# Reordering the steps of a software-pipelined mixture-of-experts layer on one core

## The chip, the cores and the metric

The kernel runs on one core of a Trainium2 chip. The metric is the device time of one execution in microseconds, the median of several runs. Engines: PE is TensorE, DVE is VectorE, ACT is ScalarE, POOL is GpSimd, SP is SyncE, which only issues transfers here.

## What is computed

Four transformer blocks follow each other on 16 batches of 256 tokens with 128 channels; each batch also has 1601 context rows with 128 channels and one conditioning vector. Blocks 0, 2 and 3 are attention blocks with 16 heads of 8 channels (self attention, cross attention over the context, an MLP). Block 1, which the change touches, is a mixture of three experts:

```python
nx = _layer_norm(x, ln_gamma, ln_beta)
q, k, v = nx @ Wq, bank @ Wk, bank @ Wv            # bank: the 1601 context rows
weights = softmax(einsum('bth,bph->btp', q, k) * H ** -0.5)
evidence = einsum('btp,bph->bth', weights, v)
combined = concatenate([nx, evidence, anchor], axis=-1)
router_probs = softmax(combined @ router_W + router_b)
h = silu(einsum('btc,ecr->bter', combined, e_w1) + e_b1)
routed = sum((einsum('bter,erh->bteh', h, e_w2) + e_b2) * router_probs[..., None], axis=-2)
g = sigmoid(silu(combined @ gate_w1 + gate_b1) @ gate_w2 + gate_b2)
return x + g * (routed @ out_w + out_b)
```

## The kernel before

The program runs four parts one after another: the modulation columns, an attention phase for block 0 (tiles pa_...), the expert layer (tiles moe_...), and an attention phase for blocks 2 and 3 (pb_...). The change lies in the expert layer alone.

The expert layer works on one batch at a time per step, with up to four batches in flight. Tokens are handled in two halves of 128 (qt 0 and 1), the 1601 context rows in 13 tiles of 128 (the last has 65), grouped in fours: groups 0 to 3, of which group 3 is the single short tile. All data is float32. Each step is a token with a name, arguments and a batch, and the steps are these:

- ln: mean and variance on DVE (L1451, L1454), normalisation on POOL (L1468). xt: PE turns the normalised tokens (L1955), ACT copies them with gain and bias (L1840). qk: PE multiplies them by the folded Wq Wk' (L1962), ACT copies.
- c g: PE turns group g of the context (L1968); ACT copies even groups (L1830), DVE odd ones (L1732), into ct. SP stores ct for a later block.
- s qt: PE makes the scores of half qt against all of ct, in four chunks of 400 keys (L1948), in four score banks of their own; DVE takes each chunk's maximum (L1739) and the negated overall maximum (L1741, L1743).
- x qt: ACT takes the exponentials of half qt, four chunks with sums (L1858).
- dn: DVE sums, takes reciprocals and builds two diagonal matrices (L1748, L1750, L1753). rb: PE spreads these over partitions (L1979), ACT copies.
- p qt g: PE turns group g of the exponentials of half qt (L1975); ACT copies even groups, DVE odd ones (L1606, L1608).
- pc: PE multiplies probabilities by context, 13 tiles (L1986); DVE scales (L1761). ev: PE multiplies by Wv (L1989), ACT copies: the evidence.
- r: PE makes router logits (L1994), DVE adds the bias, takes the maximum and subtracts it (L1769, L1772, L1774). ScalarE's exponential of them (L1877) and DVE's division (L1782 to L1786) belong to the step h 1.
- h e: PE makes the hidden block of expert e (L2000); ACT scales with bias (L1888) and takes tanh (L1891); DVE finishes the silu (L1796). g1: the same for the gate (L2003, L1883, L1885, L1792).
- e qt: PE makes all three experts' outputs of a half (L2008, L2011); DVE weighs and adds them (L1814, L1816). rt: PE turns the sum (L2021), ACT copies.
- g2: gate's second product (L2014, L2016), ACT's tanh (L1895), POOL (L1919). o: output product (L2024, L2026), DVE multiplies by the gate (L1823), POOL adds x (L1923), SP stores.

What sets the order is one list, `plan` in `expert_stages` (L1430). An entry is a name, a batch offset, and arguments: ("c", 2, 0) is group 0 of the context of batch b + 2. The list is repeated for b = -3 to 15, entries with a batch outside 0 to 15 being dropped. Every engine walks the same sequence and executes the steps that are its own, in that order; semaphores join the engines. The steps with a PE product, but for s, write to a ring of four banks of PSUM in turn, in the order of the sequence:

```python
                if k in RING:
                    N = nu[k, arg, n]
                    dst = ubank[N % RING_U]
                    wait(pe, u_free[N % RING_U], N // RING_U)
```

so a product waits until the product four ring steps before it has been moved out by ACT or DVE. Other waits that matter: s 0 waits for the copies of qk and of all four groups c; dn waits for all exponentials of its batch; DVE's r step stands in the sequence's order behind or ahead of dn; ACT's h 1 waits for DVE's r; ACT's scaling for h e waits for DVE's product of the step before it (one buffer hz); o waits for rt's copy; ev for DVE's scaling of pc.

Of the kernel before, what the change touches and what calls it, by code (L numbers as in the profile page):

```python
# [1428 lines left out]

def expert_stages(nb, groups):  # L1430

    plan = [("p", 1, 0, 2), ("p", 1, 0, 3), ("h", 0, 1), ("c", 2, 0), ("c", 2, 1), ("h", 0, 2), ("p", 1, 1, 0), ("rb", 1),
# [3 lines left out]
    out = []  # L1436
    for b in range(-3, nb):
        for tok in plan:
            n = b + tok[1]
            if 0 <= n < nb:  # L1440
                out.append((tok[0], tok[2:], n))
            if tok[0] == "ln" and b in (0, 1, nb - 3):
                out.append((("lw", "lb")[b] if b < 2 else "nx", (), 0))
    return out
# [52 lines left out]
def expert_layer(nc, kept, spec, w, x_src, x_dst, ctx_d, ctx_t_d, cols_d, rows_d, nb):  # L1497
# [7 lines left out]
    RING_U = 4  # L1505
    BIAS_ROWS = 96
    PROG = expert_stages(nb, len(TG))
    RING = ("lb", "xt", "qk", "c", "p", "rb", "pc", "ev", "r", "h", "g1", "e", "g2", "rt", "o")
    nu = {}
# [597 lines left out]
```

## Time and profile before

| | |
|---|---|
| median of 3 runs | 4965.72 us (4962.93 to 4966.64) |
| the profiled execution | 4966.64 us, span 4964.8 us, mean granted clock 0.976 |
| TensorE (PE) busy | 4562.5 us, 92% of the span |
| VectorE (DVE) busy | 4001.0 us, 81% |
| ScalarE (ACT) busy | 3561.7 us, 72% |
| GpSimd (POOL) busy | 1632.4 us, 33% |
| HBM | 86.98 MB read, 26.11 MB written |

Times in the rows are from the start of the span. A merged row gives the start, the duration from the first start to the last end, and a count. A float32 product is two matmul instructions of which each overlaps the next, so what a product costs in a full TensorE is the distance from its start to the next one's, not its duration. In the trace the clock is given as a share of 2.4 GHz: 1.00 is 2.4 GHz, 0.50 is 1.2 GHz.

### The profile page before, as it was taken

How to read it: one execution, taken by the hardware profiler on the slowest of the kernel's cores; microseconds unless marked ns; L12 is line 12 of the kernel's file. 1: busy time of each engine (PE TensorE's matmuls, PEld its weight loads, DVE VectorE, ACT ScalarE, POOL GpSimd, SP SyncE). 2: the span in 40 equal slices, each digit the busy share in tenths (PEclk: the TensorE clock that was granted, in tenths of full speed). 3: DMA queues.
4: the chain of work that ended last, by engine and by line, in shares of the span. 5: the costliest groups of instructions: out<-in, count | busy, mean ns of one | idle time of the engine just before them, and what ended most of it. 6: DMA issues, size and time to landing. Idle time of an engine off the chain costs nothing.

```text
span 4964.8 us, 122440 instructions
## 1 busy us (share of the span) xinstructions
PE 4562.5 (92%) x47748; PEld 2139.9 (43%) x47748; DVE 4001.0 (81%) x8750; ACT 3561.7 (72%) x4867; POOL 1632.4 (33%) x2319
## 2 busy tenths in 40 slices
PE   5799999999999799968999999999999999999997
PEld 2344444444443488833333444434334443333333
DVE  5698998998888355548888888888898888888885
ACT  2378788788787455526777788787777777777776
POOL 4344444444342111133332423324233232333321
PEclk9799999999999899979999999999999999999999
DMA  2211221221211222211121222221212121212110
GB/s 69 70 56 51 73 57 51 73 57 50 67 40 30 71 66 75 63 54 58 46 72 52 64 63 56 73 57 52 74 49 71 49 60 48 67 36 68 39 56 8
DMA packets 347979, 284.41 MB, mean 57 GB/s; under 512 B 52775, under 2 KB 303866, under 8 KB 347404
## 3 DMA queue, kind: packets, MB, share of 16 engines
q1 hardware_dynamic: 339048, 273.29, 19.2%
q8 instruction: 381, 6.24, 0.5%
q10 hardware_dynamic: 8356, 3.29, 0.3%
q14 instruction: 194, 1.59, 0.1%
HBM read 86.98 MB, written 26.11 MB: 23 GB/s over the span
## 4 chain that ended last, share of the span: by engine, by line
PE 42%; ACT 5%; DVE 4%; issue 4%; SPq 1%; ACTq 0%; POOL 0%; DMA 0%; POOLq 0%; DVEq 0%
PE pb_obank L1158 15%; PE pb_dbank L1171 9%; PE pb_aunit L1134 7%; ACT pb_probs L949 4%; DVE pb_c_maxs L846 4%; PE pb_aunit L1208 2%; PE pb_aunit L1218 2%; PE pb_dbank L1233 1%; PE pb_aunit L1259 1%; PE pb_aunit L1253 1%; PE pb_aunit L1243 1%; PE pb_aunit L1188 1%; PE pb_aunit L1142 1%; PE pb_aunit L1197 1%; PE pb_aunit L1179 0%
## 5 line engine op out<-in xcount | busy, mean ns | idle before, releaser
L846 DVE TENSOR_REDUCE pb_c_maxs<-pb_dbank 128x1 f32<-128x512 f32 (+1 forms) x3584 | 2046.5, 627 | 348.6 <-PE pb_dbank L1171 331.2
L949 ACT ACTIVATE pb_probs<-pb_aunit 128x1024 f32<-128x1024 f32 (+1 forms) x1792 | 1750.9, 1025 | 266.0 <-PE pb_aunit L1134 212.6
L846 DVE TENSOR_REDUCE pa_c_maxs<-pa_dbank 128x1 f32<-128x512 f32 (+1 forms) x1792 | 1024.8, 626 | 143.1 <-PE pa_dbank L1171 132.0
L949 ACT ACTIVATE pa_probs<-pa_aunit 128x1024 f32<-128x1024 f32 (+1 forms) x960 | 937.9, 1024 | 178.6 <-PE pa_aunit L1134 156.0
L1158 PE MATMUL pb_obank<-pb_probs,kept_vaug 128*9 128x256 f32 x13312 | 948.1, 382 | 2.1 <-ACT pb_probs L949 0.7
L1171 PE MATMUL pb_dbank<-kept_kst,kept_qst 62*128 62x512 bf16 (+1 forms) x4096 | 751.1, 341 | 40.6 <-DVE pb_c_maxs L846 32.7
L1134 PE MATMUL pb_aunit<-kept_qst,kept_kst 64*128 64x256 bf16 x6144 | 574.8, 273 | 103.2 <-ACT pb_probs L949 68.0
L1171 PEld LDWEIGHTS pb_dbank<-kept_kst,kept_qst 62*128 62x128 bf16 x4096 | 230.8, 93 | 557.7 <-DVE pb_c_maxs L846 397.0
L1158 PE MATMUL pa_obank<-pa_probs,kept_vaug 128*9 128x256 f32 x6656 | 468.6, 381 | 1.3 <-ACT pa_probs L949 0.8
L1171 PE MATMUL pa_dbank<-kept_kst,kept_qst 62*128 62x512 bf16 (+1 forms) x2048 | 390.7, 342 | 16.7 <-DVE pa_c_maxs L846 12.3
L1134 PEld LDWEIGHTS pb_aunit<-kept_qst,kept_kst 64*128 64x128 bf16 x6144 | 233.3, 95 | 400.7 <-ACT pb_probs L949 168.8
L1158 PEld LDWEIGHTS pb_obank<-pb_probs,kept_vaug 128*9 128x9 f32 x13312 | 243.5, 89 | 365.7 <-issue 210.3
L1134 PE MATMUL pa_aunit<-kept_qst,kept_kst 64*128 64x256 bf16 x3072 | 283.2, 272 | 36.1 <-ACT pa_probs L949 19.0
L1171 PEld LDWEIGHTS pa_dbank<-kept_kst,kept_qst 62*128 62x128 bf16 x2048 | 117.6, 93 | 277.9 <-DVE pa_c_maxs L846 183.9
L846 DVE TENSOR_REDUCE pa_z_maxs<-pa_dbank 128x2 f32<-128x512 f32 x256 | 163.9, 684 | 72.5 <-PE pa_dbank L1171 72.4
L1158 PEld LDWEIGHTS pa_obank<-pa_probs,kept_vaug 128*9 128x9 f32 x6656 | 124.2, 89 | 181.0 <-issue 105.3
L1134 PEld LDWEIGHTS pa_aunit<-kept_qst,kept_kst 64*128 64x128 bf16 x3072 | 122.9, 95 | 167.0 <-ACT pa_probs L949 70.9
L1082 POOL CAST kept_keys<-kept_keys 128x1024 bf16<-128x1024 f32 x96 | 81.9, 853 | 321.5 <-ACT kept_keys L992 321.5
L846 DVE TENSOR_REDUCE pb_z_maxs<-pb_dbank 128x2 f32<-128x512 f32 x256 | 164.7, 686 | 16.9 <-PE pb_dbank L1171 15.2
L1084 POOL TENSOR_TENSOR kept_keys<-kept_keys 128x1024 f32<-128x1024 f32 x96 | 164.1, 1709 | 7.7
L1088 POOL TENSOR_TENSOR kept_keys<-kept_keys 128x1024 bf16<-128x1024 f32 x96 | 153.9, 1603 | 7.7
L1858 ACT ACTIVATE moe_pr<-moe_bank_s,moe_nm 128x400 f32<-128x400 f32 (+1 forms) x128 | 74.3, 598 | 92.0 <-DVE moe_nm L1743 92.0
(526 smaller groups left out, 6048.3 us busy)
## 6 DMA issues: line engine op xcount, KB each, us to landing
kept_kst<-kept_keys SPq DMA_DIRECT2D x576, 200.1 KB
kept_cin<-in_ctx SPq DMA_DIRECT2D x37, 768.0 KB
context_turned<-moe_ct SPq DMA_DIRECT2D x16, 800.5 KB, 3.6
kept_qst<-pb_c_qsp SPq DMA_DIRECT2D x360, 32.0 KB
kept_turned<-context_turned SPq DMA_DIRECT2D x16, 400.5 KB
kept_turned<-context_turned SPq DMA_DIRECT2D x16, 400.0 KB
pa_z_kst<-pa_z_ksp SPq DMA_DIRECT2D x192, 32.0 KB
pb_z_qst<-pb_z_qsp SPq DMA_DIRECT2D x192, 32.0 KB
```

Source lines behind the costliest of these rows:

```text
L846: dve.tensor_reduce(dst, dbank[N % RING_D][:, 0:cnt * width].rearrange("p (s c) -> p s c", s=cnt), AX.X, ALU.max).then_inc(d_free, 1)
L949: act.activation(probs[u % RING_P][0:rows].rearrange("p a i q -> p (a i q)"), src[0:rows, :], ACT.Exp, scale=HD ** -0.5).then_inc(a_free, 1)
L1082: pool.tensor_copy(s.ksp[:, 0, part], s.kf[:, part]).then_inc(s.k_hi, 1)
L1084: pool.tensor_tensor(s.kf[:, part], s.kf[:, part], s.ksp[:, 0, part], ALU.subtract).then_inc(s.k_r, 1)
L1088: ins = pool.tensor_tensor(s.ksp[:, 2, part], s.kf[:, part], s.ksp[:, 1, part], ALU.subtract)
L1134: ins = pe.matmul(dst[:, par * 512 + h * NQ:par * 512 + (h + 1) * NQ], s.kst[b2][lo:lo + ROWS, pair, t * P:(t + 1) * P], s.qst[b2][lo:lo + ...
L1142: ins = pe.matmul(dst[0:s.last, par * 512 + pp * NQ:par * 512 + (pp + 1) * NQ], s.kst[b2][lo:lo + ROWS, 2 * q + pp, (s.kt - 1) * P:s.keys] ...
L1158: ins = pe.matmul(obank[32 * h4:32 * h4 + HD + 1, half * NQ:(half + 1) * NQ], s.vaug[i % 2][:, t, 4 * q + h4, :], src, start=(t == 0), sto ...
L1171: ins = pe.matmul(dbank[nd[tok, s.key, i, par] % RING_D][:, col:col + width], s.qst[b2][lo:lo + MAX_ROW, p, qt * P:(qt + 1) * P], s.kst[b2 ...
L1208: ins = pe.matmul(dst[:, at - t0 * P:at - t0 * P + width], w.wkp[:], src[:, at:at + width], start=True, stop=True)
L1218: ins = pe.matmul(dst[0:rows, (t - t0) * P:(t - t0 + 1) * P], (s.srct if s.has_ctx else s.xmt)[:, t * P:t * P + rows], w.wv[:], start=True ...
L1858: act.activation(pr[n % 2][qt][:, at:at + width], sbank[c][:, 0:width], ACT.Exp, bias=nm[:, qt:qt + 1], scale=SCALE, accum_out=sums[n % 2] ...
```

## The change

The list is rewritten. It has the same 33 entries, with some batch offsets changed because the list now begins elsewhere in the cycle (an entry of batch offset 3 at the end of the old list is one of offset 2 at the start of the new one), and an order that differs in the places below.

```diff
 def expert_stages(nb, groups):
 
-    plan = [("p", 1, 0, 2), ("p", 1, 0, 3), ("h", 0, 1), ("c", 2, 0), ("c", 2, 1), ("h", 0, 2), ("p", 1, 1, 0), ("rb", 1),
-            ("p", 1, 1, 1), ("g1", 0), ("c", 2, 2), ("p", 1, 1, 2), ("c", 2, 3), ("e", 0, 0), ("p", 1, 1, 3), ("e", 0, 1),
-            ("x", 2, 0), ("s", 2, 0), ("g2", 0), ("ln", 3), ("pc", 1), ("s", 2, 1), ("rt", 0), ("xt", 3), ("p", 2, 0, 0),
-            ("ev", 1), ("p", 2, 0, 1), ("qk", 3), ("x", 2, 1), ("o", 0), ("r", 1), ("dn", 2), ("h", 1, 0)]
+    plan = [("xt", 2), ("p", 1, 0, 0), ("h", 0, 0), ("qk", 2), ("x", 1, 1), ("p", 1, 0, 1), ("dn", 1), ("r", 0), ("h", 0, 1),
+            ("c", 2, 0), ("p", 1, 0, 2), ("p", 1, 0, 3), ("rb", 1), ("h", 0, 2), ("c", 2, 1), ("p", 1, 1, 0), ("c", 2, 2),
+            ("g1", 0), ("p", 1, 1, 1), ("c", 2, 3), ("s", 2, 0), ("p", 1, 1, 2), ("p", 1, 1, 3), ("e", 0, 0), ("e", 0, 1), ("g2", 0),
+            ("x", 2, 0), ("ln", 3), ("pc", 1), ("s", 2, 1), ("rt", 0), ("ev", 1), ("o", 0)]
```

Both cycles, begun at the same step and written with the batch offsets of the new list (name, arguments, batch):

```
old: rt(n-1) | xt(n+2) p00(n+1) ev(n) p01(n+1) qk(n+2) x1(n+1) o(n-1) r(n) dn(n+1) h0(n) p02 p03 h1(n) c0 c1 h2(n) p10
     rb(n+1) p11 g1(n) c2 p12 c3 e0(n) p13 e1(n) x0(n+2) s0(n+2) g2(n) ln(n+3) pc(n+1) s1(n+2) rt(n)
new: rt(n-1) ev(n) o(n-1) | xt(n+2) p00(n+1) h0(n) qk(n+2) x1(n+1) p01(n+1) dn(n+1) r(n) h1(n) c0 p02 p03 rb(n+1)
     h2(n) c1 p10 c2 g1(n) p11 c3 s0(n+2) p12 p13 e0(n) e1(n) g2(n) x0(n+2) ln(n+3) pc(n+1) s1(n+2) rt(n) ev(n+1) o(n)
```

(All c are of batch n+2, all p of batch n+1.)

## Rows read from the trace of the kernel before

**Rows 1.** Windows: window, length, busy us (and instructions) by engine, clock, DMA, GB/s.
```profile
...
1676.00:1720.00 44.00, 38.08 (x172) 27.91 (x173) 25.51 (x74) 19.93 (x54) 4.74 (x10) 0.86 0.36 108
1720.00:2110.00 390.00, 390.00 (x2288) 326.66 (x2286) 211.18 (x614) 207.42 (x550) 49.36 (x105) 1.00 0.22 67
2110.00:2148.00 38.00, 31.68 (x190) 27.38 (x190) 14.54 (x42) 15.42 (x37) 4.39 (x9) 1.00 0.04 8
```

**Rows 2.** Timeline of PE over one period of the expert layer: start, us, engine.
```profile
...
1926.38 2.86 PE L1948 MATMUL moe_bank_s<-moe_ct,moe_qk 128*128 128x401 f32 x8
...
1935.25 2.86 PE L1948 MATMUL moe_bank_s<-moe_ct,moe_qk 128*128 128x401 f32 x8
1937.94 0.38 PE L2021 MATMUL moe_bank_u<-kept_ident,moe_rt 128*128 128x128 f32 x2
...
1940.12 0.27 PE L2024 MATMUL moe_bank_u<-moe_brows,moe_ones_b 96*128 96x256 bf16 x1
...
1941.49 0.68 PE L2000 MATMUL moe_bank_u<-moe_nxt,kept_keys 128*128 128x256 f32 x2
...
1943.85 0.60 PE L2000 MATMUL moe_bank_u<-moe_nxt,kept_keys 128*128 128x256 f32 x2
...
1945.58 1.04 PE L1968 MATMUL moe_bank_u<-kept_ident,kept_cin 128*128 128x128 f32 x8
...
1954.53 2.86 PE L1948 MATMUL moe_bank_s<-moe_ct,moe_qk 128*128 128x401 f32 x8
```

**Rows 3.** Timeline of ACT in another period of the expert layer.
```profile
...
1910.21 0.38 ACT L1830 ACTIVATE moe_rtt<-moe_bank_u 128x256 f32<-128x256 f32 x1 [5.41 <-PE moe_bank_u L2021]
...
1912.45 0.59 ACT L1858 ACTIVATE moe_pr<-moe_bank_s,moe_nm 128x401 f32<-128x401 f32 x1
...
1915.40 0.84 ACT L1888 ACTIVATE moe_hz<-moe_bank_u,moe_acols 128x256 f32<-128x256 f32 x2 [0.54 <-issue]
...
1916.28 0.63 ACT L1891 ACTIVATE moe_ht<-moe_hz 128x512 f32<-128x512 f32 x1
...
1917.29 0.20 ACT L1877 ACTIVATE moe_le<-moe_lx 128x6 f32<-128x6 f32 x1
...
1919.13 0.58 ACT L1830 ACTIVATE moe_ct<-moe_bank_u 128x512 f32<-128x512 f32 x1
...
1922.55 0.47 ACT L1883 ACTIVATE moe_gz<-moe_bank_u,moe_acols 128x256 f32<-128x256 f32 x1
...
1923.06 0.42 ACT L1885 ACTIVATE moe_gt<-moe_gz 128x256 f32<-128x256 f32 x1
```

**Rows 4.** Timeline of DVE in the same period as rows 3.
```profile
...
1913.58 0.17 DVE L1769 TENSOR_TENSOR moe_lg<-moe_bank_u,moe_rrow 128x6 f32<-128x6 f32 x1 [0.42 <-PE moe_bank_u L1994]
...
1913.97 0.17 DVE L1774 TENSOR_TENSOR moe_lx<-moe_lg,moe_lm 128x6 f32<-128x6 f32 x1
...
1914.95 0.16 DVE L1748 TENSOR_REDUCE moe_tot<-moe_sums 128x2 f32<-128x8 f32 x1 [0.81 <-ACT moe_pr L1858]
...
1915.35 0.48 DVE L1753 TENSOR_SCALAR moe_diag<-kept_ident,moe_rec 128x128 f32<-128x128 f32 x2
...
1916.94 0.69 DVE L1796 SCALAR_TENSOR_TENSOR moe_hh<-moe_ht,moe_hz 128x512 f32<-128x512 f32 x1 [1.11 <-ACT moe_ht L1891]
...
1922.37 0.68 DVE L1606 COPY moe_pt<-moe_bank_u 128x512 f32<-128x512 f32 x1
...
1923.85 0.22 DVE L1732 COPY moe_ct<-moe_bank_u 128x65 f32<-128x65 f32 x1
```

**Rows 5.** Windows around thinned stretches of TensorE's work, and after two of them.
```profile
...
2137.60:2140.50 2.90, 0.01 (x1) 0.01 (x1) 1.15 (x2) 1.50 (x4) 0.00 (x0) 1.00 0.00 0
...
2544.80:2548.20 3.40, 2.35 (x17) 0.98 (x14) 3.19 (x6) 0.71 (x2) 0.00 (x0) 0.99 0.00 0
2548.20:2551.60 3.40, 3.40 (x8) 0.95 (x8) 1.32 (x7) 1.10 (x2) 0.00 (x0) 0.50 0.00 0
...
2148.90:2155.70 6.80, 3.64 (x14) 3.13 (x15) 1.12 (x6) 1.93 (x2) 2.22 (x6) 0.51 0.08 21
```

## The prediction

> **What bounds the kernel now.** I read the page first, to find the stage that the change touches: the expert layer, seen in the views by its tile names moe_..., runs from about 1676 to 2148 us of the span. The windows of that stage come next [rows 1]. The reader is to see that TensorE is busy in 390.00 of 390.00 us between 1720 and 2110, at a granted clock of 1.00, while VectorE and ScalarE are busy for a little over half of it. All idle time of TensorE lies in the head (44.00 - 38.08 = 5.9 us) and the drain (38.00 - 31.68 = 6.3 us). Then the timeline of TensorE over one period [rows 2]: the first score block of one batch starts at 1926.38, that of the next at 1954.53, so a batch costs 28.15 us, and its products follow each other without a gap worth naming (about 0.1 us in all). The middle of the stage is bound by TensorE's own work, 28.05 us a batch, and no order of the same products can be shorter. A new order can gain at the two ends, and it can lose wherever an engine must wait. Last come the timelines of ScalarE and VectorE [rows 3, 4], for the durations of what stands between two products.
>
> **The change part by part.** The list holds the same 33 steps and the built sequence the same 531 entries; no instruction, transfer or byte is added. Every step keeps its engine. What moves, with n the batch in the experts, n+1 in probabilities, n+2 in scores:
> (a) the evidence product ev(n+1) and the output product o(n) now follow rt(n) directly; before, other products stood between rt(n) and o(n);
> (b) the first hidden block h0(n) now stands ahead of qk(n+2) and of the second half's exponentials x1(n+1), where it stood behind both; on ScalarE, which works in this order, its two scalings and its tanh go first;
> (c) dn(n+1), which waits for all exponentials of n+1, now stands ahead of the router step r(n) on VectorE;
> (d) the score products s0(n+2) now follow the last transpose c3(n+2) at once; before, both expert products e(n) and one transpose stood between;
> (e) s0 is ahead of e, g2 and x0, and c1, rb, c3 shift by a few places.
> SyncE's and GpSimd's order is unchanged: both walk their own steps in the same sequence, the store of the output waits for o(n) as before, and loads of ctx are a batch or more ahead.
>
> I walk one period, t = 0 where rt(n) starts. TensorE's costs, start to start [rows 2]: a score block 2.69, rt and the five small steps behind it 2.18 (about 0.22 each for rt and xt, 0.44 each for two transposes, ev and qk), o and r 1.37 together, a hidden block h 1.73, two transposes of ctx 0.87 (g1 is half an h, 0.87). A product's result is there about 0.17 us after the next may start. A consumer starts 0.03 to 0.09 after its producer ends. The ring has four banks, so each ring step waits until the step four before it has been moved out.
>
> - Stall 1, from (a). rt ends at 0.38, its copy takes 0.38 [rows 3] and ends at 0.79; TensorE has only ev to do, until 0.65. o starts at 0.84: 0.19 lost. Then o, xt, p, h0, qk, p, r run unbroken to 5.47, h1 to 7.20, c0 and p(0,2) to 8.08.
> - Stalls 2 to 4, from (b) and (c). h0's last product ends at 3.96, ScalarE scales (0.84) and takes tanh (0.63) [rows 3] until 5.55, copies qk, and starts x1 at 5.73. From its first exponential to dn is 2.50 us (1912.45 to 1914.95) [rows 3, 4], so dn starts at 8.23 and ends at 9.11 (1914.95 to 1915.83). Only then does VectorE read the router's bank: 9.15 to 9.32, and the logits are ready at 9.71 [rows 4]. The transpose p(0,3) reuses the router's bank and starts at 9.37 in place of 8.08: 1.29 lost. ScalarE needs those logits ahead of h1: le at 9.8, scaling 10.0 to 10.84. rb reuses h1's bank: 10.89 in place of 9.48, 1.41 lost. After tanh, c0's copy (0.58) ends at 11.99, and h2 reuses its bank: 12.04 in place of 11.33, 0.71 lost.
> - Stall 5, in (e). h2 ends at 13.93; scaling, tanh, VectorE's product (0.69) and the copy of c1 (0.68) [rows 3, 4] end at 16.85. p(1,1) needs c1's bank: 16.90 in place of 15.96, 0.94 lost.
> - Stall 6, from (d). Scores read all of the turned context, so s0 waits for c3's copy. It is queued on VectorE behind g1's product, which waits for g1's scaling (0.47) and tanh (0.42), which end at 17.33, and behind p(1,1)'s copy: 17.79, 18.38, 18.53 [rows 3, 4]. s0 starts at 18.58 in place of 17.40: 1.18 lost. Before, the two expert products hid this copy.
> Behind s0 nothing waits: VectorE and ScalarE catch up during the expert products and the 6.2 us of g2 and pc (1926.38 to 1935.25, less a score block) [rows 2] and meet s1 in time, so each period starts clean. Loss a period 0.19 + 1.29 + 1.41 + 0.71 + 0.94 + 1.18 = 5.72, less the 0.1 idle that was there: 5.6 us, 28.15 to 33.8 us.
>
> How often: batches 0 to 13 have all three parts, 14 x 5.6 = 78.6 us. The period of batch 14 has no scores or context transposes: the same walk gives 3.4 us of stall, less about 0.6 of idle time that is there now: +2.8. In the head, before any expert work, only stall 6 in a smaller form: +0.6, an estimate. In the drain the router stands behind h0 on VectorE: +0.5. Sum 82.5 us.
>
> The clock. For 3.96 us (8.08 to 12.04) TensorE would now do 0.55 us of work. The rows show both outcomes [rows 5]: it kept 2.4 GHz through 2.90 us without a product at 2137.6, but after the thinned stretch at 2544.8 (2.35 busy of 3.40) it ran the next 3.40 us at half, and after the idle end of the stage it was at half for 6.80. The new gap is longer than the one survived and it is broken by little work, so I take a fall to 1.2 GHz in half of the 14 periods, each for 3.4 us full of work that then takes twice as long, 1.7 us lost: 12 us. Bounds: none (0) and 6.8 us at half in every period (14 x 3.4 = 48).
>
> The profiled execution took 4966.64 us round a span of 4964.8, and the median of the runs is 0.92 below it. 4966.64 + 82.5 + 12 = 5061; on the median 5060.
>
> **The rivals.**
> - The clock falls in every period for long. For it: the thinned stretches above. Against it: 2.90 us survived. 4965.7 + 82.5 + 48 = 5096. The Trainium skill (TensorE: Matmul & The Clock Gate, HAM oscillation) describes a loop whose wait lets the clock fall in each pass; by that rule the time is this rival's, and no row of this stage's middle shows such a wait yet.
> - The ring covers the router's lateness: if x1 did start as early as now, stalls 2 to 4 vanish and 2.3 us a period stay: 14 x 2.2 + 4 = 35, 5000 us. For it: TensorE may run four steps ahead, and ScalarE is busy only 53% of the time. Against it: the order on ScalarE is fixed, and h0 cannot be read before 3.96.
> - Faster: the new order shortens head or drain. Its place is the 5.9 + 6.3 us idle there; with ev and o right behind rt the output of each batch leaves early, and if every stall in the middle stayed within slack, half of that and the 0.1 us of each period would come back: 4965.7 - 7 = 4958. It decides only if the lost time of a period is under 0.4 us. Against it: stall 6 alone is 1.18 us.
> - No difference: TensorE full before and after. It needs the copies to be hidden, and the walk leaves nothing to hide c3's under [rows 3, 4].
>
> **How the numbers follow.** The walk with some falls of the clock 0.65 (own range 5040 to 5080, from 5.0 us a period without falls to a fall of 1.7 in each); falls everywhere and long 0.17; the ring covers the router 0.13; faster 0.03; same 0.02. Runs of this kernel differ by under 0.1%, so 0.2% (10 us) can be told from no change. The predicted time is the first case's. The range leaves out the last two and most of the third, and reaches to the clock rival: 5030 to 5100. Slower 0.95, same 0.02, faster 0.03.
>
> **What would show it.** In the changed profile: a period of 33.5 to 35 us between score blocks; TensorE's busy time in the stage's middle at 83 to 87%; waits of the transposes on VectorE's router read, of rb's product on ScalarE's scaling, of the score product on VectorE's copy of c3; VectorE's dn starting over 8 us after rt, with the router read behind it; ScalarE's x1 starting 5.7 us after rt; everything outside the stage unchanged and shifted. The prediction is wrong if the router's bank is freed before dn, if c3's copy meets an idle VectorE, or if the clock is low in most of the stage. Stalls 2 to 4 are the largest term: if the exponentials start early, 3.4 us a period go.

## The result and the profile after

The changed kernel takes 5054.32 us (5051.58 to 5058.7), the kernel before 4964.33 us in the same set of runs: 1.0183 times as long, 95% interval [1.0171, 1.0196], or 90 us slower. Forecast were 5060 us, 5030 to 5100.

The page of the profiled execution; its last two rows are 40 equal slices of the span, busy tenths and granted clock:

```profile
span 5051.0 us, 122456 instructions
...
PE 4586.7 (91%) x47748; PEld 2149.7 (43%) x47748; DVE 4001.8 (79%) x8750; ACT 3560.8 (70%) x4867; POOL 1628.4 (32%) x2319
...
PE   5799999999998788868999999999999999999997
...
PEclk9799999999999899987999999999999999999998
```

TensorE is busy for 24 us more in a span that is 86 us longer, with the same 47748 products. In the row of slices the 13th and the 15th to 17th are 8s where they were 9s, and these hold the end of the phase before and the expert layer; the rest of that row is as before. The same windows of the stage as before (busy us by engine, clock, DMA share, GB/s), the last one longer because the stage is:

```profile
...
1676.00:1720.00 44.00, 35.05 (x164) 26.62 (x163) 26.29 (x77) 19.99 (x56) 4.72 (x10) 0.93 0.27 83
1720.00:2110.00 390.00, 341.46 (x1893) 276.12 (x1894) 177.08 (x512) 171.15 (x451) 35.47 (x77) 0.98 0.18 57
2110.00:2230.00 120.00, 105.22 (x579) 86.88 (x577) 48.99 (x140) 51.11 (x133) 17.65 (x35) 0.97 0.13 35
```

Between 1720 and 2110 TensorE is now idle for 48.5 of 390 us, where it was idle for none [rows 1], and its clock is 0.98. The stage starts with the turning of a weight at 1669.5 (1674.5 before) and ends with the last output product, whose row shows the last start at 2229.8 (2146.4 before):

```profile
...
L2026 PE MATMUL moe_bank_u<-kept_turned,moe_rtt x64: 272/274/275, 1743.8 to 2229.8; 128*128 128x128 f32 x64
```

So the stage takes 560.3 us in place of 471.9: +88.4. The program before it ran 5.0 us shorter and the one after it 2.8 us longer in this execution, with identical instructions; that makes the 86.2 us of the span.

The first score block of four batches in turn, from TensorE's timeline; in brackets the idle time and who ended it:

```profile
...
1727.60 2.93 PE L1948 MATMUL moe_bank_s<-moe_ct,moe_qk 128*128 128x401 f32 x8 [1.13 <-DVE moe_ct L1732]
...
1761.30 2.93 PE L1948 MATMUL moe_bank_s<-moe_ct,moe_qk 128*128 128x401 f32 x8 [1.13 <-DVE moe_ct L1732]
...
1795.72 2.93 PE L1948 MATMUL moe_bank_s<-moe_ct,moe_qk 128*128 128x401 f32 x8 [1.13 <-DVE moe_ct L1732]
...
1829.47 2.93 PE L1948 MATMUL moe_bank_s<-moe_ct,moe_qk 128*128 128x401 f32 x8 [1.17 <-DVE moe_ct L1732]
```

The periods are 33.70, 34.42 and 33.75 us, 28.15 before [rows 2]. (The 34.42 has 0.72 us more between s0 and s1, as one period of every version has, 28.87 before; there a step for a later layer's weights stands, L1959.) Each s0 now waits for VectorE's copy of c3. Inside a period, rt at 1980.82 is t = 0, and the last two stalls are read from the period just before:

```profile
...
1963.68 0.66 PE L1975 MATMUL moe_bank_u<-kept_ident,moe_pr 128*128 128x128 f32 x4 [0.75 <-DVE moe_ct L1732]
...
1965.05 0.22 DVE L1732 COPY moe_ct<-moe_bank_u 128x65 f32<-128x65 f32 x1
...
1965.62 2.93 PE L1948 MATMUL moe_bank_s<-moe_ct,moe_qk 128*128 128x401 f32 x8 [1.23 <-DVE moe_ct L1732]
...
1980.82 0.38 PE L2021 MATMUL moe_bank_u<-kept_ident,moe_rt 128*128 128x128 f32 x2
...
1981.76 0.27 PE L2024 MATMUL moe_bank_u<-moe_brows,moe_ones_b 96*128 96x256 bf16 x1
...
1982.97 0.60 PE L2000 MATMUL moe_bank_u<-moe_nxt,kept_keys 128*128 128x256 f32 x2
...
1986.62 0.59 ACT L1858 ACTIVATE moe_pr<-moe_bank_s,moe_nm 128x401 f32<-128x401 f32 x1
...
1989.05 0.16 DVE L1748 TENSOR_REDUCE moe_tot<-moe_sums 128x2 f32<-128x8 f32 x1 [1.28 <-ACT moe_pr L1858]
...
1989.85 0.16 DVE L1769 TENSOR_TENSOR moe_lg<-moe_bank_u,kept_turned 128x6 f32<-128x6 f32 x1
...
1990.06 0.32 PE L1975 MATMUL moe_bank_u<-kept_ident,moe_pr 128*65 128x128 f32 x1 [0.83 <-DVE moe_lg L1769]
...
1990.43 0.21 ACT L1877 ACTIVATE moe_le<-moe_lx 128x6 f32<-128x6 f32 x1 [1.41 <-DVE moe_lx L1774]
1990.54 0.82 ACT L1888 ACTIVATE moe_hz<-moe_bank_u,kept_turned 128x256 f32<-128x256 f32 x2
...
1991.42 1.04 PE L1979 MATMUL moe_bank_u<-moe_diag,moe_ones 128*128 128x128 f32 x4 [1.03 <-ACT moe_hz L1888]
...
1992.56 1.22 PE L2000 MATMUL moe_bank_u<-moe_nxt,kept_keys 128*128 128x256 f32 x2
```

| | walk, t | measured, t | stall forecast | stall measured |
|---|---|---|---|---|
| o starts | 0.84 | 0.94 | 0.19 | 0.30 |
| x1 starts | 5.73 | 5.80 | | |
| dn starts | 8.23 | 8.23 | | |
| router's bank read | 9.15 | 9.03 | | |
| p(0,3) starts | 9.37 | 9.24 | 1.29 | 1.00 |
| rb starts | 10.89 | 10.60 | 1.41 | 1.25 |
| h2 starts | 12.04 | 11.74 | 0.71 | 0.70 |
| p(1,1) starts | 16.90 | 16.56 | 0.94 | 0.91 |
| s0 starts | 18.58 | 18.50 | 1.18 | 1.39 |

(For the last two rows t is counted back from s0, which stands 15.20 us ahead of the next rt, 33.70 - 15.20 = 18.50. A stall is the start less the end of the unbroken run before it, with the costs of [rows 2].) The reader is to see the router's first instruction on VectorE, moe_lg, follow dn's last at once, and the transpose into its bank, L1975 x1, start 0.05 us after it. The stalls sum to 5.55 us, which is the whole of 33.70 - 28.15.

The h2 product at 1992.56 is stretched, 1.22 us for two instructions, 0.68 before [rows 2], because the clock has fallen, so its wait for c0's copy is partly covered. In a period without a fall the view names that copy:

```profile
...
1754.54 0.70 PE L2000 MATMUL moe_bank_u<-moe_nxt,kept_keys 128*128 128x256 f32 x2 [0.43 <-ACT moe_ct L1830]
```

The fall itself came earlier, during rb, behind two waits of 1.00 and 1.25 us with one transpose (0.11 us) between them. The stretch ahead of it and the stretch at half clock:

```profile
...
1988.40:1991.64 3.24, 1.37 (x11) 0.94 (x10) 1.69 (x10) 1.80 (x7) 0.00 (x0) 1.00 0.64 180
1991.64:1995.04 3.40, 3.30 (x10) 2.55 (x10) 0.89 (x2) 1.63 (x4) 0.00 (x0) 0.50 0.00 0
```

Two whole periods without and with such a fall:

```profile
...
1829.50:1863.20 33.70, 29.39 (x166) 23.80 (x166) 15.35 (x44) 15.17 (x40) 3.20 (x7) 1.00 0.18 58
1863.20:1898.10 34.90, 30.89 (x165) 24.87 (x166) 15.35 (x44) 15.17 (x40) 3.20 (x7) 0.95 0.18 56
```

Busy time grows by 1.5 us and the period by 1.2 (33.70 to 34.92). Three of the 13 periods from s0 of batch 2 on have a fall (34.94, 34.92, 34.96 us), each the third after the one before. The stage has four more outside these periods: near 1691, 1719, 2197 and 2224. The kernel before had none between 1688 and 2148, but its head ran at half clock for 13.4 us, that of the changed kernel for 8.2. The head before, then the head of the changed kernel and its last fall:

```profile
...
1674.53:1687.90 13.37, 10.91 (x29) 6.88 (x29) 3.67 (x10) 2.14 (x4) 0.00 (x0) 0.50 0.79 223
```

```profile
...
1669.50:1677.70 8.20, 6.00 (x21) 4.32 (x21) 2.00 (x7) 2.13 (x4) 0.00 (x0) 0.51 0.76 217
1677.70:1691.00 13.30, 8.64 (x37) 5.35 (x37) 7.49 (x22) 7.13 (x22) 2.07 (x5) 1.00 0.36 109
...
2223.90:2227.30 3.40, 3.40 (x18) 3.29 (x16) 1.28 (x4) 0.00 (x0) 0.00 (x0) 0.52 0.00 0
```

### The profile page after: what moved, and what is told of

Read it like the earlier page. It is cut to its first block, busy times and chain, and to the rows that moved or that the text cites. A ratio compares the mean times of both kernels' runs of the same rounds, so it can differ in the third digit from the quotient of the medians.

```text
span 5051.0 us, 122456 instructions
## 1 busy us (share of the span) xinstructions
PE 4586.7 (91%) x47748; PEld 2149.7 (43%) x47748; DVE 4001.8 (79%) x8750; ACT 3560.8 (70%) x4867; POOL 1628.4 (32%) x2319
## 4 chain that ended last, share of the span: by engine, by line
PE 42%; ACT 5%; DVE 4%; issue 4%; ACTq 1%; POOL 0%; DMA 0%; SPq 0%; POOLq 0%; DVEq 0%
PE pb_obank L1158 15%; PE pb_dbank L1171 9%; PE pb_aunit L1134 7%; ACT pb_probs L949 4%; DVE pb_c_maxs L846 4%; PE pb_aunit L1208 2%; PE pb_aunit L1218 2%; PE pb_dbank L1233 1%; PE pb_aunit L1259 1%; PE pb_aunit L1253 1%; PE pb_aunit L1243 1%; PE pb_aunit L1188 1%; PE pb_aunit L1142 1%; PE pb_aunit L1197 1%; ACTq L942 1%
```

## Experiments

All times are medians; each ratio is to the kernel before on the same chip in the same set (4967.6, 4965.5 and 4966.8 us). "Period" is the middle value of the distances between s0 blocks in the profile, without falls of the clock unless said; it comes from one execution of each version. Single runs of the kernel before lay between 4956.5 and 4974.5 us in these sets. Letters (a) to (d) are those of the prediction. "(e)" is here the whole middle of the list, from h1 to the second expert product. It holds the shifts of c1, rb and c3 that the prediction names under (e), and also one that it does not name: h1 and c0 move ahead of p(0,2) and p(0,3). In the run of (e) alone s0 stays behind the expert products.

| run | us | ratio, 95% interval | period |
|---|---|---|---|
| before | 4964.3 | 1 | 28.15 |
| (a) ev, o behind rt | 4970.3 | 1.0008 [0.9999, 1.0017] | 28.55 |
| (b) h0 ahead | 4981.8 | 1.0032 [1.0021, 1.0043] | 29.25 |
| (c) dn ahead | 4968.2 | 1.0005 [0.9996, 1.0013] | 28.45 |
| (b) and (c) | 4994.4 | 1.0056 [1.0043, 1.0068] | 29.90 |
| (d) s0 ahead | 4980.9 | 1.0031 [1.0020, 1.0043] | 29.3 |
| (e) middle | 5009.1 | 1.0088 [1.0074, 1.0102] | 30.98 |
| all but (e) | 5005.2 | 1.0079 [1.0066, 1.0092] | 30.95 |
| changed | 5054.3 | 1.0183 [1.0171, 1.0196] | 33.70 |
| changed, r ahead of dn | 5032.3 | 1.0134 [1.0120, 1.0148] | 32.18 |
| changed, h0 behind r | 5044.3 | 1.0159 [1.0146, 1.0173] | 32.82 |
| changed, s0 behind e | 5053.7 | 1.0170 [1.0156, 1.0184] | 34.13, a fall in each |
| the same again | 5048.9 | 1.0168 [1.0154, 1.0181] | 34.14, a fall in nearly each |

### Undoing one part of the change

**The router ahead of dn.**

```diff
-            ("p", 1, 0, 1), ("dn", 1), ("r", 0), ("h", 0, 1),
+            ("p", 1, 0, 1), ("r", 0), ("dn", 1), ("h", 0, 1),
```

> The changed kernel with one swap: the router step r stands ahead of dn again. Theory (VectorE reads the router's bank late because dn, waiting for late exponentials, stands ahead of it): the router's bank is read about 2.4 us earlier, the stall of p(0,3) (1.3 us) goes, that of rb halves to about 0.7 because ScalarE still does the late exponentials first; a period of 31.7 in place of 33.7 us, so 14 x 2 = 28 us less: 5026 us. Rival 1 (the ring is simply too short for the new sequence of products, whoever is late): the ring's sequence of products is the same, so nothing changes, 5054. Rival 2 (the clock): time comes back only with the falls to 1.2 GHz, three in the stage's middle at 1.2 us each, so at most 4 us.

Measured: 5032.26, by the ratios 24 us less for a forecast 28, period 32.18. From its timeline:

```profile
...
1945.52 0.15 DVE L1769 TENSOR_TENSOR moe_lg<-moe_bank_u,moe_rrow 128x6 f32<-128x6 f32 x1
...
1946.45 0.71 PE L1975 MATMUL moe_bank_u<-kept_ident,moe_pr 128*128 128x128 f32 x5
...
1946.93 0.16 DVE L1748 TENSOR_REDUCE moe_tot<-moe_sums 128x2 f32<-128x8 f32 x1 [0.87 <-ACT moe_pr L1858]
...
1947.95 0.68 PE L1979 MATMUL moe_bank_u<-moe_diag,moe_ones 128*128 128x128 f32 x4 [0.80 <-DVE moe_diag L1753]
...
1948.87 0.70 PE L2000 MATMUL moe_bank_u<-moe_nxt,kept_keys 128*128 128x256 f32 x2 [0.23 <-ACT moe_ct L1830]
```

moe_lg now stands ahead of moe_tot, and the transposes (L1975 x5, both groups) run unbroken, so stall 2 is gone. rb (L1979) still waits 0.95 us where about 0.7 was forecast, now for dn's diagonals and not for ScalarE, and h2 0.48. So of the 1.52 us that a period gains, 1.00 is stall 2, 0.30 is from stall 3 and 0.22 from stall 4. The sequence of products is unchanged, so the ring alone (rival 1) is out, and the clock (rival 2) gave nothing back: five of 13 periods have a fall, two more than before, at 33.88 us, which is 1.70 dearer than without.

**h0 behind the router.**

```diff
-    plan = [("xt", 2), ("p", 1, 0, 0), ("h", 0, 0), ("qk", 2), ("x", 1, 1), ("p", 1, 0, 1), ("dn", 1), ("r", 0), ("h", 0, 1),
+    plan = [("xt", 2), ("p", 1, 0, 0), ("qk", 2), ("x", 1, 1), ("p", 1, 0, 1), ("dn", 1), ("r", 0), ("h", 0, 0), ("h", 0, 1),
```

> The changed kernel with the first hidden block h0 put back behind qk, x1 and r; dn stays ahead of r. Theory (the exponentials x1 are late because ScalarE first scales h0): x1 starts about 3.0 us after rt in place of 5.8, dn ends at 6.4, p(0,3) waits for nothing; rb waits 0.75 us and h2 0.7 us, because h0 and h1 now follow each other closely on ScalarE; a period of 31.8 us, 14 x 1.9 = 27 us less: 5027. If dn ahead of r were harmful by itself, p(0,3) would still wait and only a few us would come back. Rival (short ring): no change, 5054.

Measured: 5044.33, by the ratios 12 us of 27. The mechanism holds, since p(0,3) runs unbroken, dn starts 6.05 us after rt, and rb and h2 wait 0.81 and 0.70 us as forecast; the size does not. qk waits for xt's copy (0.31 us idle, 0.47 from start to start), which I had left out (with h0 gone only the four transposes of one step lie between), so x1 starts at 3.61 and not at 3.0; p(1,1) and s0 wait as before (0.91 and 1.29). The gain was 0.9 us a period: 1.00 of stall 2 and 0.44 of stall 3, less qk's wait. The forecast 1.9 was more than the waits named for it could give, even without qk's. There are five falls in 13 periods, and a fall costs 1.69 us here.

**The scores behind the experts, twice.**

```diff
-            ... ("c", 2, 3), ("s", 2, 0), ("p", 1, 1, 2), ("p", 1, 1, 3), ("e", 0, 0), ("e", 0, 1), ("g2", 0),
+            ... ("c", 2, 3), ("p", 1, 1, 2), ("p", 1, 1, 3), ("e", 0, 0), ("e", 0, 1), ("s", 2, 0), ("g2", 0),
```

> The changed kernel with the score products s0 put back behind both expert products. Theory: the copy of c3 is hidden again, but the first expert product then waits about 0.5 us for the bank of p(1,1), whose copy stands on VectorE ahead of c3's; 1.2 - 0.5 = 0.7 us a period, 10 us less: 5044. If nothing else stood behind the copy, 1.2 us a period, 17 us: 5037. Rival (s0 waits for something that moves with it, the exponentials of the half before): no gain, 5054.

> The same kernel as the run with the scores put back behind the expert products, once more. Theory (the order gains 0.7 us a period, and a fall of the clock to 1.2 GHz in every period, each 1.1 us, hides the gain in most executions): executions fall into two groups, near 5043 with few falls (a period of 33.0 us without one) and near 5054 with a fall in every period. Rival (the order gains nothing, the one short execution was chance): one group at 5054, and in the profile a period without a fall is 33.7 us.

Measured: 5053.65 (five executions from 5041.77 to 5056.46), and in the second set 5048.89 (5047.85 to 5050.26). The stall moved as forecast: the first expert product waits 0.4 us for p(1,1)'s copy, s0 for nothing. But the time gives most of it back: by the ratios it is 6 to 7 us less than that of the changed kernel, with intervals that overlap, and in the two profiles the stage is 0.5 and 2.5 us shorter, where 10 were forecast. Windows of the second profile, each about one period (the first is one exactly), then its s0 blocks:

```profile
...
1766.98:1800.47 33.49, 30.06 (x171) 24.23 (x170) 15.22 (x46) 15.28 (x40) 3.19 (x7) 1.00 0.19 58
...
1790.00:1824.10 34.10, 30.23 (x170) 24.35 (x171) 15.93 (x46) 16.61 (x43) 3.20 (x7) 1.00 0.19 58
1824.10:1858.30 34.20, 30.76 (x166) 24.47 (x165) 14.86 (x44) 15.02 (x41) 3.19 (x7) 0.95 0.18 56
1858.30:1892.40 34.10, 30.85 (x165) 24.70 (x165) 14.89 (x45) 15.06 (x40) 3.20 (x7) 0.95 0.19 58
1892.40:1926.50 34.10, 30.80 (x165) 24.73 (x165) 14.98 (x45) 15.14 (x41) 3.20 (x7) 0.95 0.18 57
```

```profile
...
1766.98 2.86 PE L1948 MATMUL moe_bank_s<-moe_ct,moe_qk 128*128 128x401 f32 x8
...
1800.47 2.86 PE L1948 MATMUL moe_bank_s<-moe_ct,moe_qk 128*128 128x401 f32 x8
...
1834.94 2.86 PE L1948 MATMUL moe_bank_s<-moe_ct,moe_qk 128*128 128x401 f32 x8
```

The period from 1766.98 to 1800.47, 33.49 us, is the one with the extra 0.72 and has no fall: 32.77 without it, 0.9 less than the changed kernel's 33.70. It is the only period without a fall from s0 of batch 1 on in both profiles. From there on every period has its fall (0.95), and they settle at 34.14 us, 0.4 more than 33.70. So, by this one period, the order gains 0.9 us and falls of the clock cost 1.37 us a period. That the executions fall into two groups, as I expected of the second set, was not seen: its times lie together, between the two.

### One part of the change alone, in the order of before

**(a): ev and o behind rt.**

```diff
-            ... ("rt", 0), ("xt", 3), ("p", 2, 0, 0), ("ev", 1), ("p", 2, 0, 1), ("qk", 3), ("x", 2, 1), ("o", 0), ("r", 1),
+            ... ("rt", 0), ("ev", 1), ("o", 0), ("xt", 3), ("p", 2, 0, 0), ("p", 2, 0, 1), ("qk", 3), ("x", 2, 1), ("r", 1),
```

> The kernel before with part (a) alone: ev and o directly behind rt. Theory: o waits 0.3 us for rt's copy; qk and with it the exponentials come 0.9 us later, which the later steps of the old order still cover: 28.45 us a period, 4 us, 4971. Rival: the later exponentials push h1 and rb on ScalarE too and cost another 0.5 to 1 us a period: 4978 to 4985.

Measured: 4970.30, period 28.55. By the time alone it can't be told from no change; the period says +0.40, near the forecast 0.30 and below the rival's 0.8 and more.

**(b): h0 ahead.**

```diff
-            ("ev", 1), ("p", 2, 0, 1), ("qk", 3), ("x", 2, 1), ("o", 0), ("r", 1), ("dn", 2), ("h", 1, 0)]
+            ("ev", 1), ("p", 2, 0, 1), ("h", 1, 0), ("qk", 3), ("x", 2, 1), ("o", 0), ("r", 1), ("dn", 2)]
```

> The kernel before with part (b) alone: h0 ahead of qk and of the exponentials x1; dn stays behind r. Theory (late exponentials do harm mostly through the dn and the router read queued behind them): 0.3 us for h0's wait for ev, and about 0.7 us where c1 and h2 wait for banks whose movers stand behind x1 and dn: 1.0 us a period, 14 us, 4981. Rival (h0 ahead is the whole of the loss of stalls 2 to 4): 3.4 us a period, 5014.

Measured: 4981.76, period 29.25, +1.10, as forecast (1.0); the rival's 3.4 us a period is out.

**(c): dn ahead of the router.**

```diff
-            ... ("x", 2, 1), ("o", 0), ("r", 1), ("dn", 2), ("h", 1, 0)]
+            ... ("x", 2, 1), ("o", 0), ("dn", 2), ("r", 1), ("h", 1, 0)]
```

> The kernel before with part (c) alone: dn ahead of r, the exponentials early as before. Theory: the router's bank is read about 6.1 us after rt, h1 needs it 0.2 to 0.3 us earlier: 0.3 us a period, 4 us, 4971, hardly to be told from no change by the time but by the period in the profile (28.4 in place of 28.15). Rival (dn ahead is the harmful part whatever the exponentials do): over 1 us a period, over 4981.

Measured: 4968.15, period 28.45, +0.30, as forecast; the time alone can't be told from no change.

**(b) and (c) together**, both edits above.

> The kernel before with parts (b) and (c) together. Theory (they multiply: dn waits for late exponentials and the router read waits for dn): c0 waits 1.5 us for the router's bank beside 0.3 for h0; 1.8 us a period or more, 25 us, 4990, more than the sum of the two alone. Rival (the parts add): what the two runs alone give together.

Measured: 4994.42, period 29.90, +1.75, where the two alone sum to 1.40: they do make each other dearer, by 0.35 us. The single waits were not as forecast: c0 waits 0.67 us and not 1.5 for the router's bank, h0 0.42, and h1 0.51, which the forecast does not name. The chain in its timeline:

```profile
...
1901.07 0.16 DVE L1748 TENSOR_REDUCE moe_tot<-moe_sums 128x2 f32<-128x8 f32 x1 [1.55 <-ACT moe_pr L1858]
...
1901.87 0.16 DVE L1769 TENSOR_TENSOR moe_lg<-moe_bank_u,kept_turned 128x6 f32<-128x6 f32 x1
...
1902.08 1.09 PE L1968 MATMUL moe_bank_u<-kept_ident,moe_cin 128*128 128x128 f32 x8 [0.51 <-DVE moe_lg L1769]
...
1902.45 0.21 ACT L1877 ACTIVATE moe_le<-moe_lx 128x6 f32<-128x6 f32 x1 [0.93 <-DVE moe_lx L1774]
```

dn (moe_tot) at the end of the late exponentials, then the router's read (moe_lg), then 0.05 us later the transposes of c0 and c1 (L1968) that need its bank, and le behind the logits.

**(d): the scores ahead.**

```diff
-            ... ("c", 2, 3), ("e", 0, 0), ("p", 1, 1, 3), ("e", 0, 1), ("x", 2, 0), ("s", 2, 0), ("g2", 0),
+            ... ("c", 2, 3), ("s", 2, 0), ("e", 0, 0), ("p", 1, 1, 3), ("e", 0, 1), ("x", 2, 0), ("g2", 0),
```

> The kernel before with one part of the change alone: s0 directly behind c3. Theory: s0 waits for the copy of c3 (and c2's), which ends 0.8 to 0.9 us after c3's product in the old order: 0.85 us a period, 12 us: 4976. The stall is smaller than in the changed kernel (1.2) because the old order has p(1,2) between c2 and c3 and its ScalarE and VectorE are not late. Rival (the four-deep ring and the separate score banks cover it): 4964.

Measured: 4980.85, period 29.28 to 29.46:

```profile
...
1869.11 2.93 PE L1948 MATMUL moe_bank_s<-moe_ct,moe_qk 128*128 128x401 f32 x8 [0.90 <-DVE moe_ct L1732]
...
1898.57 2.93 PE L1948 MATMUL moe_bank_s<-moe_ct,moe_qk 128*128 128x401 f32 x8 [1.07 <-ACT moe_pt L1830]
```

+1.1 to 1.3 a period, not the forecast 0.85: TensorE is idle 0.90 us ahead of one s0, until VectorE's copy of c3, and 1.07 ahead of the other, where the view names a copy of ScalarE; from start to start the wait is some 0.2 us longer than that idle time, since a product's end overlaps it.

**(e): the middle.**

```diff
-    plan = [("p", 1, 0, 2), ("p", 1, 0, 3), ("h", 0, 1), ("c", 2, 0), ("c", 2, 1), ("h", 0, 2), ("p", 1, 1, 0), ("rb", 1),
-            ("p", 1, 1, 1), ("g1", 0), ("c", 2, 2), ("p", 1, 1, 2), ("c", 2, 3), ("e", 0, 0), ("p", 1, 1, 3), ("e", 0, 1),
+    plan = [("h", 0, 1), ("c", 2, 0), ("p", 1, 0, 2), ("p", 1, 0, 3), ("rb", 1), ("h", 0, 2), ("c", 2, 1), ("p", 1, 1, 0),
+            ("c", 2, 2), ("g1", 0), ("p", 1, 1, 1), ("c", 2, 3), ("p", 1, 1, 2), ("p", 1, 1, 3), ("e", 0, 0), ("e", 0, 1),
```

> The kernel before with part (e) alone, the middle of the list: h1 directly behind h0, rb between p(0,3) and h2, c1 behind h2; exponentials, dn, r, ev and o where they were, s0 behind the expert products. Theory (hidden blocks too close for ScalarE's single buffer: scaling, tanh and VectorE's product must end before the next): rb waits 0.8 us for h1's scaling, h2 0.7 for c0's copy, p(1,1) 1.0 for c1's copy, the first expert product 0.5 for that of p(1,1): 3.0 us a period, 42 us, 5007, with a few us more where the clock falls. Rival (stalls 3 to 5 came from the late router alone, and the middle is harmless): under 5 us.

Measured: 5009.08, period 30.98, +2.83. TensorE's four waits, in brackets with their releasers:

```profile
...
1914.94 0.71 PE L1979 MATMUL moe_bank_u<-moe_diag,moe_ones 128*128 128x128 f32 x4 [0.59 <-ACT moe_hz L1888]
...
1916.09 0.70 PE L2000 MATMUL moe_bank_u<-moe_nxt,kept_keys 128*128 128x256 f32 x2 [0.43 <-ACT moe_ct L1830]
...
1921.00 0.65 PE L1975 MATMUL moe_bank_u<-kept_ident,moe_pr 128*128 128x128 f32 x4 [0.74 <-DVE moe_ct L1732]
...
1922.52 0.34 PE L2008 MATMUL moe_bank_u<-moe_brows,moe_ones_b 96*128 96x384 bf16 x1 [0.26 <-DVE moe_pt L1606]
```

rb for ScalarE's scaling of h1, h2 for the copy of c0, p(1,1) for the copy of c1, the expert product for the copy of p(1,1): the four that were named, and no late router is in this kernel. From start to start they are 0.75, 0.71, 0.91 and 0.42 us, 2.8 together. The rival, that the middle is harmless, is out. One thing differs from the changed kernel: here h1 stands directly behind h0, while there qk, p(0,1) and r lie between them.

**All but (e)**: the changed kernel with its middle as before.

```diff
-    plan = [("xt", 2), ("p", 1, 0, 0), ("h", 0, 0), ("qk", 2), ("x", 1, 1), ("p", 1, 0, 1), ("dn", 1), ("r", 0), ("h", 0, 1),
-            ("c", 2, 0), ("p", 1, 0, 2), ("p", 1, 0, 3), ("rb", 1), ("h", 0, 2), ("c", 2, 1), ("p", 1, 1, 0), ("c", 2, 2),
-            ("g1", 0), ("p", 1, 1, 1), ("c", 2, 3), ("s", 2, 0), ("p", 1, 1, 2), ("p", 1, 1, 3), ("e", 0, 0), ("e", 0, 1), ("g2", 0),
-            ("x", 2, 0), ("ln", 3), ("pc", 1), ("s", 2, 1), ("rt", 0), ("ev", 1), ("o", 0)]
+    plan = [("xt", 2), ("p", 1, 0, 0), ("h", 0, 0), ("qk", 2), ("x", 1, 1), ("p", 1, 0, 1), ("dn", 1), ("r", 0),
+            ("p", 1, 0, 2), ("p", 1, 0, 3), ("h", 0, 1), ("c", 2, 0), ("c", 2, 1), ("h", 0, 2), ("p", 1, 1, 0), ("rb", 1),
+            ("p", 1, 1, 1), ("g1", 0), ("c", 2, 2), ("p", 1, 1, 2), ("c", 2, 3), ("s", 2, 0), ("e", 0, 0), ("p", 1, 1, 3),
+            ("e", 0, 1), ("g2", 0), ("x", 2, 0), ("ln", 3), ("pc", 1), ("s", 2, 1), ("rt", 0), ("ev", 1), ("o", 0)]
```

> The changed kernel with the middle of the list back in the old order, parts (a), (b), (c) and (d) kept. Theory: o 0.3, h1 0.8 for the copy of p(0,1) behind h0's product, c0 0.7 for the router's bank, s0 1.1: 2.9 us a period, 41 us, 5007; about the sum of the parts run alone (0.4 + 1.75 + 1.15 = 3.3 us a period, 46 us, 5012). Rival (the parts cover each other, since a TensorE that is already late finds later banks free): about the largest part, 1.75 us a period, 4990.

Measured: 5005.21, period 30.95, +2.80, against 0.40 + 1.75 + 1.15 = 3.30 for the parts, so they cover each other by 0.5 us. With (e) it comes to 2.80 + 2.83 = 5.63 for the 5.55 of the whole change: the two halves add. Seen from the changed kernel, the old middle gives back 33.70 - 30.95 = 2.75 us.

## Why the prediction was right, and where not

The bound and its consequence held: TensorE was full, none of the ten other orders that were run was faster than the kernel before, and every wait showed. "Sum 82.5 us" (its 14 x 5.6 is 78.4 as printed, and not 78.6): the six stalls are all there, at the forecast places and with the forecast releasers, 5.55 for 5.6 us a period. Single sizes were off by up to 0.3 us (stall 2 was 1.00 for 1.29, stall 6 1.39 for 1.18), and it is luck that these cancelled. 14 x 5.55 = 77.7 us, and three falls in the 13 periods make 3.7. The other 7.0 of the stage's 88.4 us hold the terms for head, batch 14 and drain (3.9 forecast) and four more falls, less what the kernel before lost by its longer half clock in the head. They are not divided here, so those three terms are neither confirmed nor refuted. No term stood for the clock in the head, though the profiles differ there: from the first s0 to the second the kernel before took 18.23 us at a clock of 0.86, the version with (c) alone 15.78 at 1.00. Of the signs, TensorE's busy time in the middle was 88% by the view, just above the 83 to 87% given, since the idle time shown is shorter than the stalls from start to start.

The clock's term, "a fall in half of the 14 periods, each 1.7 us lost: 12 us", was too large: the three falls that can be priced cost 1.2 us each, 3.7 in 13 periods where the term has 11. The price was too high for this kernel, though right for two of its relatives (1.70 and 1.69), and the share (3 of 13 for a half) was a guess between bounds. The account under it was also not quite this: the fall did not need the 3.96 us up to h2, it came 2.6 us into them, behind the first two waits. The rival that the clock falls in every period did not happen here, but it did in the version with s0 behind e, where it took back the gain of the periods (34.14 for 33.70 us) and left the stage 0.5 and 2.5 us shorter in the two profiles. The rule of the Trainium skill (TensorE: Matmul & The Clock Gate, HAM oscillation), a loop whose own waits let the clock fall in each pass, agrees in its outcome with that run, whose later windows all have 0.95, and not with the changed kernel, where most have 1.00. The page tells it of one wait of 3 to 5 us for a transfer in each pass; here the waits are several, of at most 1.4 us.

One account was wrong in its attribution. Stalls 3 and 4 were put down to (b) and (c) alone, and the list of the parts does not name h1's move ahead of p(0,2) and p(0,3). (e) alone already has rb and h2 waiting with the router on time, and putting r ahead of dn in the changed kernel left rb waiting for 0.95 us. Half of the loss goes with the middle of the list: 2.83 us when it is added to the old order, 2.75 when it is taken out of the new one. In both, rb and h2 stand close behind h1, and that this closeness is the cause is read from the waits; no run moved rb or h2 alone. The rival "the ring covers the router's lateness" fell, since the transpose that needs the router's bank waits for the router's read in the profile. Faster and no difference had nothing for them.

## What to carry to other kernels

When the engine that bounds a stage is full, walk one period with durations from the trace, engine by engine and bank by bank, before reordering its list: here that gave the new period to 0.1 us, with single waits off by up to 0.3 us. Look on each in-order engine for an instruction that waits for something late and stands ahead of one that frees a buffer; a swap of two such steps costs little where the input is early (+0.30 us a period) and more where it is late (29.90 - 29.25 = 0.65 with h0 ahead, 1.52 in the changed kernel). A step that must be copied out before a bulk product can start needs other products between the two.

## What the runs showed of the hardware

Short waits can cost twice. With some 4 us of thinned work in each period, TensorE's clock fell from 2.4 to 1.2 GHz in some periods for 3.4 us at a time, and a fall cost 1.2 to 1.7 us of the period. No single wait was longer than 1.4 us: in the 3.24 us ahead of the fall at 1991.6, which hold two waits, TensorE was busy for 1.37 us. In the version with s0 behind e, whose one period without a fall comes to 32.8 us, the period settled at 34.13 us with a fall in each, all within 0.03 us of it once settled, in both of its profiles; a saving of 0.9 us in the program's own waits did not arrive in the period. The versions with less thinned work, 28.45 to 30.98 us a period, had no fall in the stage's middle (granted clock 1.00 from 1720 to 2110). What decides whether a version settles there was not tried further.
